# Softmax sums from the operation that makes the products, inverted small and spread by transfers; image blocks of the product matrix by transposes

## The chip, the cores and the metric

One of the eight cores of a Trainium2 chip runs the whole program. Its engines work side by side and meet only at semaphores: TensorE (PE in the profile; PEld is its weight load), VectorE (DVE), ScalarE (ACT), GpSimd (POOL) and SyncE (SP), which here issues most of the transfers. The metric is the device time of one execution in microseconds (us). The kernel before takes 3166.66 us, the median of three runs from 3163.76 to 3177.85.

## The reference

64 images of 96x96 are cut into 36 patches each and embedded, a class token is put in front (37 rows), and 128 text rows are put behind: 165 rows of width 256 for each batch element. Attention over them has 16 heads of width 16 and keeps, in every row of scores, only the 49 largest. A mixture of 64 experts (8 chosen for each token, at most 128 tokens each) and a shared expert follow. The part that the change touches:

```python
scores = jnp.einsum('bhid,bhjd->bhij', q, k) * scale
topk_scores, indices = jax.lax.top_k(scores, topk)
masked = jnp.full_like(scores, -jnp.inf)
masked = masked.at[bi, hi, ti, indices].set(topk_scores)
attn = jax.nn.softmax(masked, axis=-1)
out = jnp.einsum('bhij,bhjd->bhid', attn, v)
```

## The kernel before, in words

Everything is fp32. For one batch element, "the batch" below, the 16 heads of 165 rows each are laid one behind the other as 2640 rows of scores, in 21 tiles of 128 rows by 165 columns (`NT` = 21; tile 10 is shared by the two halves of the heads). `S` holds the negated scores, `E` their exponentials, and `PR`, the products, is `E` where a score is among the 49 largest of its row (its threshold is `TV`) and zero elsewhere.

The program is written out in full (no loop): `batches` calls each engine's `iteration(i, r)` for i from -1 to 66, and in one iteration four batches are in flight. Batch i+1 is embedded, normalised and projected (`front_...`). Batch i has its scores made on PE (`scores`), copied by DVE (`take`), exponentiated and counted by ACT (`exps`, `count`), 42 counts in all. Batch i-1 has its thresholds found by DVE and POOL and then its 21 products made by DVE (`mask`, in the order `MORDER`, in pieces of two or three tiles). Batch i-2 has its products transposed by PE (`transposes`, six pieces) and copied out of PSUM by ACT (`transposed`, into `PTT` for the 128 text columns and `PTI` for the 37 image columns), and then `context`, the output projection and a layer norm. Batch i-3 has shared expert, routing and storing. The order of the calls in each engine's `iteration` is the order of its queue; nothing else sets it. Below, an iteration is taken to begin with DVE's first `take(i, r, 0)` (line L1045).

The softmax is divided late. `context(i-2, r, "sums")` multiplies the transposed products by matrices of ones (`ONESZ`, `ONESH`), so that each row's sum of products stands in all 16 rows of its head in PSUM bank `bY`; `context(i-2, r, "values")` multiplies them by the values into `bX`, both on L1672. An fp32 matmul shows as two passes in the trace, a transpose as one, so each of the two takes 64 passes of 165 columns. DVE inverts all of `bY`, 128x330 (`RD`, L1242), and multiplies `bX` by it (`CT`, L1247). PE then makes the first scores of batch i+1 (`scores(i+1, 0)`, L1630), projects `CT` (`back_proj`, L1681), and DVE adds that to the input (`HM`, L1251). The rest of batch i-2's layer norm and the last five products of batch i-1 end DVE's iteration.

The image columns of the products are transposed in pairs of tiles: tile p goes to partitions 0 to 36 of PSUM bank `bI` by a transpose (L1649, one pass), tile 10+p to partitions 64 to 100 by a matmul with the identity (L1650, which also holds both of its passes).

SP's queue in an iteration: the rows of batch i-3 for the experts (`store_x`, two transfers, which wait for DVE's L1312), its output (`store_out`, two), the 16 transfers of 16x165 that spread the queries of batch i+1 on the diagonals of `QA` and `QB` (`diagonal`, L415; they wait for the last scores of batch i, `scores(i, 6)`), then text and image rows of batch i+2, and a small one. `scores(i+1, 0)` waits for all 16 (`s_diag`) and for `KZ` from POOL.

After the last batch comes a phase of its own, from about 2876 us of the span, in which the 64 experts run; the change doesn't touch it.

## Time and profile before

| | |
|---|---|
| median of three runs | 3166.66 us (3163.76 to 3177.85) |
| profiled execution | 3176.11 us, its span 3174.4 us |
| busy: PE, PEld | 2639.3 us (83%), 2095.4 us (66%) |
| busy: DVE, ACT, POOL | 2587.3 us (82%), 2483.8 us (78%), 2209.5 us (70%) |
| chain that ended last, by engine | PE 34%, ACT 24%, DVE 16%, issue 8%, POOL 6%, DMA 6% |
| its longest lines | PE L1672 9%, ACT L857 7%, ACT L845 7%, DVE L1237 5% |
| `RECIPROCAL RD` (L1242) | 142.1 us busy in 64, 2221 ns each, 82.2 us idle before them |

The profile is one execution; its own time is 9.5 us above the median. No engine is busy all the time and three are busy for about four fifths of it, so shares of busy time don't say what bounds the kernel: the waits between the engines, iteration by iteration, do. "Idle before" is what an engine stood still just before a group, and the name behind it the one that came last by the profile.

### The profile page before, as it was taken

Reading aid. Unit: us, or ns where it says so; the run is one execution under the profiler, and the core shown is the slowest. Engines: PE = TensorE matmul, PEld = TensorE weight load, DVE = VectorE, ACT = ScalarE, POOL = GpSimd, SP = SyncE. Lnnn points to the kernel's source line nnn. Section 1 sums busy time; section 2 is a strip of 40 time slices with the busy share of each in tenths; the row PEclk is TensorE's granted clock in tenths of the full one; section 3 lists DMA queues with packets and bytes.
Section 4 is the critical chain, followed back from the end, with each engine's and each line's share of the span. In section 5 each row is a group of like instructions: output and inputs, shape, how many; then the busy total and the mean of one; then the engine's idle time right before and its main releaser. Section 6 shows DMA issues by size and latency. Waiting matters only on the chain.

```text
span 3174.4 us, 81801 instructions
## 1 busy us (share of the span) xinstructions
PE 2639.3 (83%) x21905; PEld 2095.4 (66%) x21905; DVE 2587.3 (82%) x11585; ACT 2483.8 (78%) x11137; POOL 2209.5 (70%) x4328
## 2 busy tenths in 40 slices
PE   4588988888888888898888888888888888774887
PEld 3466766767666666676666666766667676544776
DVE  1698888989889898998898899989989988842444
ACT  2998988989888898898898898988888888811111
POOL 3457777777777777777777777777777777635665
PEclk8799999999999999999899999999999999876998
DMA  2001011000000100000000010001000000005886
GB/s 61 11 24 23 15 24 24 20 22 20 23 20 19 24 20 23 23 20 22 21 20 23 20 24 23 19 20 24 20 22 20 23 18 16 14 11 133 225 216 148
DMA packets 184208, 119.02 MB, mean 37 GB/s; under 512 B 100304, under 2 KB 175244, under 8 KB 183724
## 3 DMA queue, kind: packets, MB, share of 16 engines
q1 hardware_dynamic: 149356, 94.33, 10.9%
q0 software_dynamic: 34368, 19.34, 3.9%
q8 instruction: 168, 2.75, 0.4%
q14 instruction: 316, 2.59, 0.3%
HBM read 66.81 MB, written 33.40 MB: 32 GB/s over the span
## 4 chain that ended last, share of the span: by engine, by line
PE 34%; ACT 24%; DVE 16%; issue 8%; POOL 6%; DMA 6%; another core or an unknown queue 4%; SPq 1%; DVEq 0%; POOLq 0%; ACTq 0%
PE bank L1672 9%; ACT JK L857 7%; ACT E L845 7%; DVE PR L1237 5%; DMA out<-E,X 4%; PE bank L1633 3%; PE bank L1601 3%; PE bank L1650 3%; PE bank L1699 3%; ACT PTT L881 2%; DVE RD L1242 2%; ACT JL L870 2%; PE bank L1630 2%; PE bank L1646 2%
## 5 line engine op out<-in xcount | busy, mean ns | idle before, releaser
L857 ACT ACTIVATE JK<-S,thr 128x165 f32<-128x165 f32 x2688 | 1120.5, 422 | 15.8 <-POOL thr L615 8.7
L672 POOL DMA_INDIRECT slot_token<-TOKI,SLOT x512 | 543.2, 1061 | 224.9 <-issue 194.6
L653 POOL TENSOR_SCALAR X<-S,nt 128x165 f32<-128x165 f32 x1344 | 592.5, 460 | 79.4 <-DVE LIST L1120 70.6
L845 ACT ACTIVATE E<-bank,nb 128x165 f32<-128x165 f32 x1344 | 517.8, 407 | 101.4 <-POOL cnt L635 81.5
L857 ACT ACTIVATION_READ_ACCUMULATOR JK<-S,thr 128x1 f32 x2688 | 512.1, 191 | 0.0
L1237 DVE SCALAR_TENSOR_TENSOR PR<-S,TV,E 128x165 f32<-128x165 f32 x1344 | 452.9, 391 | 0.1
L1045 DVE TENSOR_SCALAR_CACHE_REDUCE S<-bank 128x165 f32<-128x165 f32 x1344 | 361.1, 317 | 68.2 <-PE bank L1630 32.6
L1120 DVE MAX8 LIST<-X 128x8 f32<-128x165 f32 x1344 | 350.5, 314 | 6.5 <-DVE X L1110 0.7
L1646 PE MATMUL bank<-IDENT,PR 128*128 128x128 f32 x1344 | 225.2, 285 | 123.9 <-DVEq L1228 67.5
L1110 DVE TENSOR_TENSOR X<-X,flip 128x495 int32<-128x495 int32 x448 | 296.6, 663 | 0.0
L1650 PE MATMUL bank<-IDENT,PR 128*37 128x128 f32 x1408 | 294.9, 292 | 0.0
L1630 PE MATMUL bank<-KZ,QA 128*128 128x165 f32 x1408 | 263.1, 330 | 36.0 <-DMA QB<-QT 23.5
L845 ACT ACTIVATION_READ_ACCUMULATOR E<-bank,nb 128x1 f32 x1344 | 290.7, 216 | 0.0
L1672 PE MATMUL bank<-PTT,ONESZ 128*32 128x165 f32 x2048 | 171.2, 385 | 120.6 <-ACT PTI L886 89.1
L1646 PEld LDWEIGHTS bank<-IDENT,PR 128*128 128x128 f32 x1344 | 155.6, 145 | 170.2 <-DVEq L1228 77.9
L1633 PE MATMUL bank<-KZ,QB 128*128 128x165 f32 x1408 | 264.7, 324 | 0.0
L1630 PEld LDWEIGHTS bank<-KZ,QA 128*128 128x128 f32 x1408 | 215.8, 200 | 64.2 <-issue 27.3
L695 POOL DMA_INDIRECT slot_token<-PACKI,PACK x176 | 193.6, 1100 | 81.2 <-issue 65.6
L870 ACT ACTIVATE JL<-X,tiny 128x165 f32<-128x165 f32 x576 | 241.8, 435 | 5.3 <-POOL X L653 5.3
L1633 PEld LDWEIGHTS bank<-KZ,QB 128*128 128x128 f32 x1408 | 218.5, 199 | 24.3 <-issue 23.9
L881 ACT ACTIVATE PTT<-bank 128x512 f32<-128x512 f32 x320 | 192.2, 601 | 26.6 <-PE bank L1650 14.9
L1242 DVE RECIPROCAL RD<-bank 128x330 f32<-128x330 f32 x64 | 142.1, 2221 | 82.2 <-PE bank L1672 78.7
(214 smaller groups left out, 6780.8 us busy)
## 6 DMA issues: line engine op xcount, KB each, us to landing
S<-in_w_gate SPq DMA_DIRECT2D x64, 192.0 KB
S<-in_w_up SPq DMA_DIRECT2D x64, 192.0 KB
E<-in_w_down SPq DMA_DIRECT2D x64, 192.0 KB
x_rows<-X SPq DMA_DIRECT2D x64, 160.0 KB
H<-in_txt SPq DMA_DIRECT2D x64, 128.0 KB
QA<-QT SPq DMA_DIRECT2D x512, 10.3 KB
QB<-QT SPq DMA_DIRECT2D x512, 10.3 KB
out<-OT SPq DMA_DIRECT2D x64, 128.0 KB
```

The source lines that it names most:

```text
L653: last = pool.tensor_scalar(X[n % DEEP][:, t % GROUP, :], S[r % 2][:, t, :], nt[r % 2][:, t:t + 1], DOWN, ALU.add, ALU.mult)
L672: pool.indirect_dma_start(slot_token, bass.IndirectOffsetOnAxis(SLOT[r % 2][:, 0, k:k + 1], 0), TOKI[r % 2][:, :], None, bounds_check=SLOT ...
L845: act.activation(E[r % 2][:, t, :], chunks(bS[g % 3], GROUP, T)[:, t % GROUP, :], ACT.Exp, bias=nb[:, t:t + 1], scale=-1.0, accum_out=sz[: ...
L857: act.activation(JK[:, t % 4, :], S[r % 2][:, t, :], ACT.Sign, bias=(t0, t1)[n][:, t:t + 1], scale=-1.0, accum_out=(c0, c1)[n][:, t:t + 1] ...
L1045: dve.tensor_scalar(S[r % 2][:, t, :], chunks(bS[g % 3], GROUP, T)[:, t % GROUP, :], 1.0, None, ALU.mult, ALU.min, accum_out=nb[:, t:t + 1 ...
L1120: dve.max(LIST[:, 0, WIN * t:WIN * t + WIN], X[n % DEEP][:, t % GROUP, :]).then_inc(s_list, 1)
L1237: dve.scalar_tensor_tensor(PR[:, t, :], S[r % 2][:, t, :], TV[:, t:t + 1], E[r % 2][:, t, :], ALU.is_le, ALU.mult).then_inc(s_prob, 1)
L1630: last = pe.matmul(o, QA[:, P * t:P * t + P], KZ[:, 0, :], start=True, stop=(t < MIXED))
L1633: last = pe.matmul(o, QB[:, at:at + P], KZ[:, 1, :], start=(t > MIXED), stop=True)
L1646: pe.transpose(bT[:, P * k:P * k + P], PR[:, t, IMG:T], IDENT[:, :])
L1650: last = pe.matmul(bI[UPPER:UPPER + IMG, at:at + P], PR[:, MIXED + p, 0:IMG], IDENT[:, :], start=True, stop=True, skip_group_check=True)
L1672: last = pe.matmul(o[2 * HD * g:2 * HD * (g + 1)], w, p, start=(n == 0), stop=(n == 3), skip_group_check=True)
```

## The change

Four things are changed.

- The sums. `mask` now lets the operation that makes a tile of products also accumulate them along the row (`accum_out=den[:, t:t + 1]`), 21 times in an iteration, and so does the slow path in `general`. The 64 passes of `context("sums")` and the matrices of ones are gone; `context` is now `values` alone.
- The inversion. `RECIPROCAL RD` over 128x330 is gone; `inverse(i-2)` inverts `den`, 128x21, on DVE one iteration later than the products were made, behind the first three `take` operations.
- The spreading. PE transposes `inv` to 21x128 (`turned`, ahead of its first `transposes`), ACT copies that to `LINE` (`line`, ahead of its first `exps`), SP stores `LINE` in DRAM (`file_inverses`, first in its iteration), and eight transfers of 16x2x165 (`spread_inverses`, between `store_x` and `store_out`) bring it back as `RD`, each head's line on its 16 partitions. `CT` is made from that `RD`.
- The image blocks. For p from 1 to 10 the matmul with the identity is a transpose of 101 columns, whose last 37 land in partitions 64 to 100; the transpose of tile p then overwrites partitions 0 to 36. For p = 0 it stays a matmul.

Counts of semaphores (`BP` 9 to 8, `BD` 27 to 26, and every wait on them) are renumbered for the operations that are gone.

The diff, cut to its core; what is left out is renumbering and the removed matrices of ones:

```diff
@@ -82,6 +82,7 @@
 
         x_rows = nc.dram_tensor("x_rows", (tokens + CAP, XW), fp32).ap()
         slot_token = nc.dram_tensor("slot_token", (SLOTS, 1), i32).ap()
+        inverses = nc.dram_tensor("inverses", (NT, P), fp32).ap()
 
 
...
@@ -270,8 +272,9 @@
         s_tr, TR_N = sem("s_tr"), len(QUADS)
         s_trt, s_tri = sem("s_trt"), sem("s_tri")
         TRI_N = -(-PAIRS // 4)
-        s_bp, BP = sem("s_bp"), 9
-        s_bd, BD = sem("s_bd"), 27
+        s_bp, BP = sem("s_bp"), 8
+        s_inv, s_turned, s_line, s_filed, s_rd = [sem(what) for what in ("s_inv", "s_turned", "s_line", "s_filed", "s_rd")]
+        s_bd, BD = sem("s_bd"), 26
         s_ba, BA = sem("s_ba"), 7
         s_bg, BG = sem("s_bg"), 2
         s_tok, s_ptok = sem("s_tok"), sem("s_ptok")
...
@@ -414,21 +417,35 @@
                     p = HD * (h % HALF)
                     sp.dma_start(dst[p:p + HD, at:at + T], QT[p:p + HD, h // HALF, :]).then_inc(s_diag, 16)
 
+            def file_inverses(b):
+                sp.wait_ge(s_line, b + 1)
+                gated()
+                sp.dma_start(inverses, LINE[:, :]).then_inc(s_filed, 16)
+
+            def spread_inverses(b):
+                sp.wait_ge(s_filed, 16 * (b + 1))
+                gated()
+                ahead(sp, s_bd, BD * (b - 1) + 1, b - 1)
+                gated()
+                rows = inverses.rearrange("t p -> (t p)")[0:ROWS].rearrange("(k h n) -> h k n", k=KC, h=HALF)
+                for h in range(HALF):
+                    sp.dma_start(RD[HD * h:HD * h + HD, :, :], rows[h].partition_broadcast(HD)).then_inc(s_rd, 16)
+
...
@@ -442,8 +459,13 @@
                     load_text(1, 1)
                     load_patches(1)
                     load_image(0, 0)
+                if has(i - 2):
+                    file_inverses(i - 2)
                 if has(i - 3):
                     store_x(i - 3, (r - 3) % RING)
+                if has(i - 2):
+                    spread_inverses(i - 2)
+                if has(i - 3):
                     store_out(i - 3, (r - 3) % RING)
                 if has(i + 1):
                     diagonal(i + 1, 0)
...
@@ -885,17 +897,24 @@
                     at, w = 4 * P * (n // 2), min(4, PAIRS - 4 * (n // 2)) * P
                     act.activation(PTI[0:UPPER + IMG, at:at + w], bI[0:UPPER + IMG, 0:w], ACT.Copy).then_inc(s_tri, 1)
 
+            def line(b):
+
+                act.wait_ge(s_turned, b + 1)
+                if not known(b) or b:
+                    act.wait_ge(s_filed, 16 * b)
+                act.activation(LINE[:, :], bY[0:NT, 3 * P:4 * P], ACT.Copy).then_inc(s_line, 1)
+
             def back_xt(b):
+                act.wait_ge(s_bp, BP * b + 3)
+                act.activation(X2T[:, :, :], chunks(bY, KC, T), ACT.Copy).then_inc(s_ba, 1)
+
...
@@ -905,6 +924,8 @@
                                    accum_out=s8[:, c:c + 1]).then_inc(s_ba, 1)
 
             def iteration(i, r):
+                if has(i - 2):
+                    line(i - 2)
                 if has(i):
                     exps(i, r, 0)
                 if has(i - 3):
...
@@ -1223,7 +1244,8 @@
                             dve.wait_ge(s_slow, n + 2 + k)
                             dve.scalar_tensor_tensor(PR[:, bass.ds(g * GROUP + k, 1), :].rearrange("p a n -> p (a n)"), W[k], GONE,
                                                      E[r % 2][:, bass.ds(g * GROUP + k, 1), :].rearrange("p a n -> p (a n)"),
-                                                     ALU.is_lt, ALU.mult).then_inc(s_slow, 1)
+                                                     ALU.is_lt, ALU.mult,
+                                                     accum_out=den[:, bass.ds(g * GROUP + k, 1)]).then_inc(s_slow, 1)
                         dve.wait_ge(s_slow, n + 1 + 2 * GROUP)
                 dve.sem_inc(s_sure, 1)
 
@@ -1233,30 +1255,35 @@
                     dve.wait_ge(s_sel, SEL * i + 5)
                     dve.wait_ge(s_exp, EX_N * (i + 1))
                     ahead(dve, s_tr, TR_N * i, i - 1)
+                    ahead(dve, s_inv, i, i - 1)
                 for t in MORDER[lo:hi]:
                     dve.scalar_tensor_tensor(PR[:, t, :], S[r % 2][:, t, :], TV[:, t:t + 1], E[r % 2][:, t, :],
-                                             ALU.is_le, ALU.mult).then_inc(s_prob, 1)
-
-            def back_ctx(b, r):
+                                             ALU.is_le, ALU.mult, accum_out=den[:, t:t + 1]).then_inc(s_prob, 1)
+
+            def inverse(b):
+
+                dve.wait_ge(s_sure, b + 1)
+                dve.wait_ge(s_prob, NT * (b + 1))
+                ahead(dve, s_turned, b, b - 1)
+                gated()
+                dve.reciprocal(inv[:, :], den[:, :]).then_inc(s_inv, 1)
+
+            def back_ctx2(b):
+                dve.wait_ge(s_rd, 16 * HALF * (b + 1))
                 dve.wait_ge(s_bp, BP * b + 1)
-                dve.reciprocal(RD[:, :, :], chunks(bY, KC, T)).then_inc(s_bd, 1)
-
-            def back_ctx2(b):
-                dve.wait_ge(s_bd, BD * b + 1)
+                dve.tensor_tensor(CT[:, :, :], chunks(bX, KC, T), RD[:, :, :], ALU.mult).then_inc(s_bd, 1)
+
...
@@ -1353,6 +1380,8 @@
                     front_embed2(0)
                 if has(i):
                     take(i, r, 0)
+                if has(i - 2):
+                    inverse(i - 2)
                 if has(i - 3):
                     back_norm(i - 3, (r - 3) % RING)
                 if has(i):
@@ -1459,8 +1488,6 @@
                     small(i - 1)
                     mask(i - 1, (r - 1) % RING, 4, 6)
                     within(i - 1)
-                if has(i - 2):
-                    back_ctx(i - 2, (r - 2) % RING)
                 if has(i - 1):
                     mask(i - 1, (r - 1) % RING, 6, 8)
                     sure_rows(i - 1)
...
@@ -1646,9 +1674,14 @@
                     pe.transpose(bT[:, P * k:P * k + P], PR[:, t, IMG:T], IDENT[:, :])
                 for p in range(2 * n, min(2 * n + 2, PAIRS)):
                     at = P * (p % 4)
-                    pe.transpose(bI[0:IMG, at:at + P], PR[:, p, 0:IMG], IDENT[:, :])
-                    last = pe.matmul(bI[UPPER:UPPER + IMG, at:at + P], PR[:, MIXED + p, 0:IMG], IDENT[:, :],
-                                     start=True, stop=True, skip_group_check=True)
+                    if p == 0:
+                        pe.matmul(bI[UPPER:UPPER + IMG, at:at + P], PR[:, MIXED, 0:IMG], IDENT[:, :],
+                                  start=True, stop=True, skip_group_check=True)
+                    else:
+
+                        hi = (MIXED + p) * T + IMG
+                        pe.transpose(bI[0:UPPER + IMG, at:at + P], rows[:, hi - UPPER - IMG:hi], IDENT[:, :])
+                    last = pe.transpose(bI[0:IMG, at:at + P], PR[:, p, 0:IMG], IDENT[:, :])
                 last.then_inc(s_tr, 1)
 
             def sure(i):
@@ -1656,25 +1689,30 @@
                 pe.wait_ge(s_sel, SEL * i + 12)
                 pe.matmul(bT[0:1, 0:1], okc[:, :], ONES[:, 0:1], start=True, stop=True).then_inc(s_flag, 1)
 
-            def context(i, r, what):
-                if what == "sums":
-                    pe.wait_ge(s_trt, TR_N * (i + 1))
-                    pe.wait_ge(s_tri, TRI_N * (i + 1))
-                    ahead(pe, s_bd, BD * i, i - 1)
+            def turned(b):
+
+                pe.wait_ge(s_inv, b + 1)
+                if not known(b) or b >= 2:
+                    pe.wait_ge(s_bd, BD * (b - 2) + 20)
+                pe.transpose(bY[0:NT, 3 * P:4 * P], inv[:, :], IDENT[:, :]).then_inc(s_turned, 1)
+
+            def values(i, r):
+                pe.wait_ge(s_trt, TR_N * (i + 1))
+                pe.wait_ge(s_tri, TRI_N * (i + 1))
+                ahead(pe, s_bd, BD * (i - 1) + 11, i - 1)
                 for hf in range(KC):
-                    o = chunks(bX if what == "values" else bY, KC, T)[:, hf, :]
+                    o = chunks(bX, KC, T)[:, hf, :]
                     skip = MIXED * P * hf
                     for n, (a, c) in enumerate(((0, 0), (0, 1), (1, 0), (1, 1))):
                         for g in range(4):
                             h = HALF * hf + 2 * g + a
                             p = PTT[:, T * h:T * h + T] if c == 0 else PTI[:, T * h - skip:T * h - skip + T]
-                            w = VZ[r][:, c, 2 * HD * h:2 * HD * (h + 1)] if what == "values" else (ONESZ, ONESH[hf])[c][:, a, :]
-                            last = pe.matmul(o[2 * HD * g:2 * HD * (g + 1)], w, p, start=(n == 0), stop=(n == 3),
-                                             skip_group_check=True)
+                            last = pe.matmul(o[2 * HD * g:2 * HD * (g + 1)], VZ[r][:, c, 2 * HD * h:2 * HD * (h + 1)], p,
+                                             start=(n == 0), stop=(n == 3), skip_group_check=True)
                 last.then_inc(s_bp, 1)
 
             def back_proj(b):
-                pe.wait_ge(s_bd, BD * b + 2)
+                pe.wait_ge(s_bd, BD * b + 1)
                 for c in range(2):
                     lo = IMG if c == 0 else 0
                     for k in range(KC):
@@ -1683,7 +1721,8 @@
                 last.then_inc(s_bp, 1)
 
             def back_xt(b, r):
-                pe.wait_ge(s_bd, BD * b + 9)
+                ahead(pe, s_line, b + 2, b if not known(b) or b + 1 < n_batch else -1)
+                pe.wait_ge(s_bd, BD * b + 8)
                 for c in range(2):
                     n, lo, hi = parts(c)
                     for k in range(KC):
...
@@ -1733,6 +1772,7 @@
                     front_embed(0)
                     front_embed(1)
                 if has(i - 2):
+                    turned(i - 2)
                     transposes(i - 2, 0)
                 if has(i - 3):
                     back_xt(i - 3, (r - 3) % RING)
@@ -1770,8 +1810,7 @@
                     front_v(i + 1)
                 if has(i - 2):
                     transposes(i - 2, 5)
-                    context(i - 2, (r - 2) % RING, "sums")
-                    context(i - 2, (r - 2) % RING, "values")
+                    values(i - 2, (r - 2) % RING)
                 if has(i + 1):
                     scores(i + 1, 0)
                 if has(i - 2):
```

In all rows below, a name in front of `<-` is what the instruction writes, and the number at the front its source line, which the change moves by some 20 to 40. On SP's queue, one iteration from `store_x` to the last of the diagonal transfers, before:

```order
L426 DMA x_rows<-X 128x320 [waits s_bd]
L427 DMA x_rows<-X 37x320
L420 DMA out<-OT 128x256 [waits s_bd]
L421 DMA out<-OT 37x256
L415 DMA QA<-QT 16x165 [waits s_fa,s_score]
L415 DMA QA<-QT 16x165 x7
L415 DMA QB<-QT 16x165 [waits s_fa,s_score]
L415 DMA QB<-QT 16x165 x7
```

and after:

```order
L423 DMA inverses<-LINE 21x128 [waits s_line]
L443 DMA x_rows<-X 128x320 [waits s_bd]
L444 DMA x_rows<-X 37x320
L432 DMA RD<-inverses 16x2x165 [waits s_filed,s_bd]
L432 DMA RD<-inverses 16x2x165 x7
L437 DMA out<-OT 128x256 [waits s_bd]
L438 DMA out<-OT 37x256
L418 DMA QA<-QT 16x165 [waits s_fa,s_score]
L418 DMA QA<-QT 16x165 x7
L418 DMA QB<-QT 16x165 [waits s_fa,s_score]
L418 DMA QB<-QT 16x165 x7
```

A store of the line of inverses stands ahead of `store_x`, and eight transfers to `RD` stand between `store_x` and `store_out`, so ahead of the sixteen to `QA` and `QB`.

On ACT's queue, the end of the counts of one iteration and the start of the next, before:

```order
L857 ACTIVATE JK,cnt<-S,thr 128x165 [waits s_cnt]
L857 ACTIVATE JK,cnt<-S,thr 128x165
L857 ACTIVATE JK,cnt<-S,thr 128x165 [waits s_cnt]
L845 ACTIVATE E,sz<-bank,nb 128x165 [waits s_take,s_prob,s_up]
L845 ACTIVATE E,sz<-bank,nb 128x165 x2
L890 ACTIVATE X2T<-bank 128x330 [waits s_bp]
```

and after:

```order
L869 ACTIVATE JK,cnt<-S,thr 128x165
L869 ACTIVATE JK,cnt<-S,thr 128x165 [waits s_cnt]
L905 ACTIVATE LINE<-bank 21x128 [waits s_filed,s_turned]
L857 ACTIVATE E,sz<-bank,nb 128x165 [waits s_take,s_prob,s_up]
L857 ACTIVATE E,sz<-bank,nb 128x165 x2
L909 ACTIVATE X2T<-bank 128x330 [waits s_bp]
```

The copy to `LINE`, which waits for PE's transpose of the inverses, stands ahead of the first exponentials.

On DVE's queue, from the sixth product of an iteration to the addition of the projection, before:

```order
L1237 SCALAR_TENSOR_TENSOR PR<-S,TV,E 128x165 x2
L1178 SCALAR_TENSOR_TENSOR OK<-ab,GD 128x21 [waits s_sel]
L1242 RECIPROCAL RD<-bank 128x330 [waits s_bp]
L1237 SCALAR_TENSOR_TENSOR PR<-S,TV,E 128x165 x2
L1183 SCALAR_TENSOR_TENSOR OKV,okc<-SP,OK 128x21 [waits s_sel]
L1247 TENSOR_TENSOR CT<-bank,RD 128x330 [waits s_bp,s_bd]
L1237 SCALAR_TENSOR_TENSOR PR<-S,TV,E 128x165 x8
L1251 TENSOR_TENSOR HM<-bank,H 128x512 [waits s_bp]
```

and after:

```order
L1260 SCALAR_TENSOR_TENSOR PR,den<-S,TV,E 128x165 x2
L1199 SCALAR_TENSOR_TENSOR OK<-ab,GD 128x21 [waits s_sel]
L1260 SCALAR_TENSOR_TENSOR PR,den<-S,TV,E 128x165 x2
L1204 SCALAR_TENSOR_TENSOR OKV,okc<-SP,OK 128x21 [waits s_sel]
L1274 TENSOR_TENSOR CT<-bank,RD 128x330 [waits s_bp,s_rd]
L1260 SCALAR_TENSOR_TENSOR PR,den<-S,TV,E 128x165 x8
L1278 TENSOR_TENSOR HM<-bank,H 128x512 [waits s_bp]
```

The inversion of 128x330 between the products is gone, `CT` waits for the transfers (`s_rd`) and for PE, and each product now also writes `den`.

## Rows read from the trace of the kernel before

**Rows 1.** Windows: stretch, its length, busy time (and instructions) of each engine, PEclk, DMA.
```profile
600.00:2600.00 2000.00, 1733.77 (x14919) 1364.32 (x14918) 1802.85 (x8223) 1779.91 (x8064) 1484.11 (x3035) 0.95 0.09 21
```

**Rows 2.** Groups by line and form, 600 to 2600 us: busy us, mean ns | idle before.
```profile
L845 ACT ACTIVATE E<-bank,nb 128x165 f32<-128x165 f32 x985 | 379.7, 408 | 74.5 <-POOL cnt L635 64.2 <-DVE S L1045 5.7 <-POOL nt L637 3.4
...
L1237 DVE SCALAR_TENSOR_TENSOR PR<-S,TV,E 128x165 f32<-128x165 f32 x987 | 334.3, 393 | 0.1
...
L1650 PE MATMUL bank<-IDENT,PR 128*37 128x128 f32 x1034 | 214.2, 289 | 0.0
...
L1242 DVE RECIPROCAL RD<-bank 128x330 f32<-128x330 f32 x47 | 104.4, 2221 | 51.6 <-PE bank L1672 50.0 <-remote 1.3
...
L883 ACT ACTIVATE PTT<-bank 128x128 f32<-128x128 f32 x47 | 13.1, 278 | 4.6 <-PE bank L1650 2.6 <-issue 1.0
```

**Rows 3.** Timeline of DVE, one iteration and the next's start: start, us, what, [idle].
```profile
1104.49 0.33 DVE L1045 TENSOR_SCALAR_CACHE_REDUCE S<-bank 128x165 f32<-128x165 f32 x1 [0.26 <-DVE PR L1237]
...
1111.25 0.50 DVE L1276 SCALAR_TENSOR_TENSOR TH<-TH,bank 96x330 f32<-96x330 f32 x1 [0.99 <-ACT TH L894]
...
1137.09 2.22 DVE L1242 RECIPROCAL RD<-bank 128x330 f32<-128x330 f32 x1 [1.21 <-PE bank L1672]
...
1140.90 0.50 DVE L1247 TENSOR_TENSOR CT<-bank,RD 128x330 f32<-128x330 f32 x1 [0.93 <-PE bank L1672]
...
1143.73 0.69 DVE L1251 TENSOR_TENSOR HM<-bank,H 128x512 f32<-128x512 f32 x1
...
1147.09 0.33 DVE L1045 TENSOR_SCALAR_CACHE_REDUCE S<-bank 128x165 f32<-128x165 f32 x1 [0.26 <-DVE PR L1237]
```

**Rows 4.** Timeline of SP's queue, the same iteration: start, us, transfer.
```profile
1122.59 0.33 SPq L426 DMA_DIRECT2D x_rows<-X  x1
...
1123.77 0.30 SPq L421 DMA_DIRECT2D out<-OT  x1
1124.97 4.98 SPq L415 DMA_DIRECT2D QA<-QT  x8
1130.13 5.30 SPq L415 DMA_DIRECT2D QB<-QT  x8
```

**Rows 5.** Timeline of PE, the same iteration, from the sums to the projection.
```profile
1132.94 0.49 PE L1672 MATMUL bank<-PTT,ONESZ 128*32 128x165 f32 x8 [2.44 <-ACT PTI L886]
...
1139.77 0.30 PE L1672 MATMUL bank<-PTI,VZ 128*32 128x165 f32 x1 [0.24 <-issue]
1140.00 1.39 PE L1630 MATMUL bank<-KZ,QA 128*128 128x165 f32 x6
1141.46 1.99 PE L1681 MATMUL bank<-WO,CT 128*128 128x256 f32 x8
```

**Rows 6.** Timeline of ACT, the same iteration: PTI, last count, next iteration's first exponential.
```profile
1132.36 0.48 ACT L886 ACTIVATE PTI<-bank 101x384 f32<-101x384 f32 x1
...
1146.57 0.19 ACT L857 ACTIVATION_READ_ACCUMULATOR JK<-S,thr 128x1 f32 x1
1148.05 0.40 ACT L845 ACTIVATE E<-bank,nb 128x165 f32<-128x165 f32 x1 [1.29 <-POOL cnt L635]
```

**Rows 7.** Timeline of SP at the start: a broadcast of one DRAM row to partitions.
```profile
13.05 0.30 SPq L370 DMA_DIRECT2D BT<-in_b_tok  x1
```

**Rows 8.** Timeline of SP's queue: diagonal transfers of an early iteration.
```profile
277.58 6.63 SPq L415 DMA_DIRECT2D QB<-QT  x7
```

**Rows 9.** Timeline of PE: the scores that waited for them.
```profile
285.52 1.11 PE L1630 MATMUL bank<-KZ,QA 128*128 128x165 f32 x6 [1.79 <-DMA QB<-QT]
```

**Rows 10.** One line's instructions, L1183, with accumulator: ns min/median/max.
```profile
L1183 DVE SCALAR_TENSOR_TENSOR OKV<-SP,OK x64: 165/174/204, 123.5 to 2807.5; 128x21 f32<-128x21 f32 x64
```

**Rows 11.** The same view of L1178, without accumulator.
```profile
L1178 DVE SCALAR_TENSOR_TENSOR OK<-ab,GD x64: 165/173/307, 122.8 to 2798.2; 128x21 f32<-128x21 f32 x64
```

**Rows 12.** Timeline of DVE: the accumulator's read and the next operation.
```profile
123.63 0.08 DVE L1183 DVE_READ_ACCUMULATOR OKV<-SP,OK 128x1 f32 x1
123.63 2.49 DVE L1237 SCALAR_TENSOR_TENSOR PR<-S,TV,E 128x165 f32<-128x165 f32 x8
```

74 lines of the change are left out of this document (32 added, 42 removed).

## The prediction

> **What bounds the kernel now.** I read the windows first. Between 600 and 2600 us DVE is busy 1803, ACT 1780 and PE 1734 of 2000 us [rows 1], and `RECIPROCAL RD`, once in each iteration, stands there 47 times [rows 2]: an iteration takes 2000/47 = 42.6 us, in which DVE works 38.4, ACT 37.9 and PE 36.9. No engine is full; each stands still about 4 to 5 us because it waits for another. So I looked for the waits in the groups by line, and then put one iteration of average length in order of time: it begins at 1104.49, the next at 1147.09, 42.60 us later [rows 3]. The reader is to see four things in it.
>
> Its end is a chain. ACT's copy to `PTI` ends at 1132.84 [rows 6]; PE starts the sums at 1132.94; DVE has waited 1.21 us when it can invert them at 1137.09 [rows 3, 5]. `CT` waits another 0.93 and starts at 1140.90; the projection follows at 1141.46; `HM` starts at 1143.73 without a wait, and the next iteration 3.36 us after it [rows 3, 5].
>
> ACT is almost as long. It has its last count ready at 1146.76, waits 1.29 us and starts the first exponentials at 1148.05, 0.96 us after DVE's new iteration began [rows 3, 6]. The name behind that wait is POOL's, but what ends last there is DVE's `take`, whose three operations fill just this time. ACT's own round is therefore 42.60 - 1.29 = 41.31 us. Over 47 iterations it waits 74.5 us there, 1.6 each [rows 2].
>
> In mid-iteration DVE waits for ACT: 0.99 us for `TH` [rows 3]. What ACT does later, DVE does later.
>
> SP sends `store_x` and `store_out` from 1122.59 to 1124.07, waits 0.90 us for the last scores, and sends the sixteen diagonal transfers from 1124.97 to 1135.43, 10.46 us [rows 4]. A last one lands about 1.3 us after its issue: in an early iteration they ended at 284.21 and the scores that waited for them started at 285.52 [rows 8, 9]. Here that is 1136.7, and PE wants them at 1140.00 [rows 5]: 3.3 us to spare.
>
> **The change, step by step, in that iteration.**
>
> DVE's work. Out goes the inversion, 2.14 us to the next start (2.22 less the overlap that successive DVE rows show). In come 21 accumulations. The one product operation with an accumulator in this trace takes 174 ns against 173 for its like without, and the operation behind its accumulator's read starts with that read [rows 10, 11, 12]; lower bound 0, upper bound the read counted in full, 21 x 0.08 = 1.7 us. I take 0.015 each, 0.3 us, since the row shows an overlap. The small inversion has no row: 21/330 of 2.22 us is 0.14, plus the fixed part that the 174 ns of a 21-element operation show: 0.3 us. Work falls by 1.5 us.
>
> The Trainium skill ("Vector Engine (DVE) Microarchitecture Reference", section 7, Points that are easy to get wrong) says that an `S2S2D2_STT` operation with two SBUF sources that aren't bf16 runs at half throughput, as no read port is left for the accumulator. If the products were such operations, it is the rival "half speed" below; rows 10 and 11 speak against it, since 21 elements more would show.
>
> The start of an iteration. The inversion stands behind the first three `take`, so it ends some 1.05 us into the iteration; PE's transpose of it takes about 0.3 (a pass there is 289 ns), ACT's copy 0.2 to 0.28 (a 128x128 copy is 278) [rows 2]. ACT's first exponential then starts 1.75 us into the iteration, where it started at 0.96. PE's first transposes are held back too, and with them `X2T` and `TH`: I take the shift of ACT, and through the wait for `TH` of DVE and SP, as 0.95 us. What is queued behind ACT's copy is its whole iteration.
>
> SP's queue. The store of `LINE` goes out early and meets nothing. The eight transfers to `RD` don't: they stand ahead of the diagonal ones. Their issue has no row. The nearest is a broadcast from DRAM to partitions, 0.30 us [rows 7]; the other end is the diagonal transfer of the same 16 partitions, 4.98/8 = 0.62 [rows 4], which goes from SBUF to SBUF. I take the broadcast and a gap, 0.35, so 2.8 us, and keep 5.0. SP is then ready for the diagonals at 1124.07 + 0.95 + 2.8 = 1127.8, they end at 1138.3 and land at 1139.6. `RD` itself lands before 1130 and is hidden.
>
> The tail. Values alone start at 1132.94 + 0.95 = 1133.9. Sums took 4.1 us and values 2.9; PE has stood still just before, and I give the values the pace of the sums, so they end at 1138.0. DVE was ready for the inversion at 1137.09 - 1.21 = 1135.88, and two products and a small one, 0.74 us (what is left between 1137.09 and 1140.90 less 2.14 and the wait of 0.93), lead to `CT`: 1135.88 + 0.95 + 0.74 = 1137.6, so it hardly waits; `CT` and eight products take 2.83 (1140.90 to 1143.73) and 0.2 for the accumulators, and it is ready for `HM` at 1141.0 [rows 3]. But PE's next scores need the diagonals: 1139.6, where they started at 1140.00. They take 0.95 (six passes in 1.11 [rows 9], less the overlap with what follows) and the projection 1.9 (1.99 [rows 5], likewise): `HM` at 1142.5, after 1.5 us of waiting, where it was at 1143.73. With five products at 0.015 each behind it, the next iteration starts 1.1 us earlier: 41.5 us.
>
> ACT's round. 41.31 + 0.2 for the copy + 0.15 because PE's transposes come later relative to it = 41.7 us. The ten image blocks lose one of three passes each, some 0.1 to 0.2 us each on PE (a pass of 128 columns at 1.2 to 2.4 GHz). PE is behind no wait that lasts, so I count them 0; if every short wait of ACT for PE profited, it would be 0.3 us an iteration.
>
> The sum. The two rounds, 41.5 and 41.7, are almost equal, and each varies, so that the later one decides each time; I add 0.15 and get 41.85, a gain of 0.75 us. In some 60 iterations all four batches are in flight: 45 us. The profiled execution's own time 3176.11 becomes 3131; the median shown is 9.5 below that execution, so **3122 us**.
>
> **Rivals.**
>
> *SP decides.* If a transfer to `RD` costs what a diagonal one costs, 0.62, the eight take 5.0 us, the diagonals land at 1141.8, `HM` starts at 1144.7 and the iteration gets 1.1 us longer than before: +65 us, 3230. For it: same partitions, same queue. Against: the DRAM row [rows 7] and those of SP's stores, 0.33 and 0.30 [rows 4]. It decides from 0.50 us each, where the new round equals 42.6.
>
> *ACT alone decides.* If the eight cost 0.30 or less and the image blocks shorten ACT's short waits, the round is 41.31 + 0.2 - 0.3 = 41.2: 1.4 x 60 = 84 us, 3083. For it: PE loses 64 of its passes in an iteration and ten more.
>
> *Nothing to be seen.* The shift at the start is not 0.95 but 1.6 (each hand-over from DVE to PE to ACT 0.2 dearer); the diagonals are then 0.65 later and ACT's round too: 42.3 to 42.5, within 16 us of before. For it: three engines in a row at a place where ACT already waits.
>
> *Half speed.* Each product costs its 165 elements again, 0.17 us: 3.6 us in an iteration. Eight of them, behind `CT`, use up the 1.5 us wait at `HM`, and the five behind it are all path: the first six and the two ahead of `CT` delay it by 1.4 - 0.4 = 1.0, the eight by 1.4, so `HM` at 1143.4, the next start 0.9 later still: +0.5 us, 30 us slower, 3197.
>
> That the change doesn't do what it says can be left out, as far as the order of the queues tells: the sums' passes are gone.
>
> **How the numbers follow.** Forecast 0.45; ACT alone 0.15; nothing to be seen 0.17; SP decides 0.18; half speed 0.05. A difference of 0.5%, 16 us, is about what a measurement can tell. The forecast's own range, with the transfers at 0.30 to 0.42 us and 0 to 0.3 for the image blocks, is 3090 to 3150. Faster: the forecast and ACT alone, 0.60. Same: 0.18. Slower: 0.22. The range from 3078 to 3205 takes in ACT alone and half speed, and leaves out the far part of SP's case and little below.
>
> **What would show each step right or wrong.** Right: in the groups, the product operation still near 390 ns with 21 more reads of the accumulator in an iteration; `CT` waiting a few tenths; a new wait of 1 to 2 us of DVE at `HM` and of PE at the first scores of batch i+1, the latter released by the transfers to `QB`; ACT's wait ahead of `LINE` and the exponentials together under 1 us; SP's rows to `RD` near 0.3 us. Wrong: rows to `RD` of 0.6 us (SP decides), products above 500 ns (half speed), no wait for `QB` at all (ACT alone), or ACT standing still over 1.5 us ahead of `LINE`.

## The result, and the profile after

The changed kernel takes 3258.47 us (median of 10 runs, 3247.38 to 3266.59), the kernel before 3175.62 beside it (3163.76 to 3190.79): ratio 1.0259, 95% interval 1.0237 to 1.0281. It is 83 us slower where 45 faster were forecast. The span of its profiled execution is 3255.9 us.

I read the same views as of before. First the window that answers to [rows 1] (columns as there):

```profile
600.00:2600.00 2000.00, 1496.05 (x11059) 1263.26 (x11059) 1647.49 (x8869) 1712.16 (x7818) 1412.56 (x2925) 0.88 0.11 25
```

All four engines work less than before, DVE 1647 instead of 1803 us, PE 1496 instead of 1734, and the window holds 46 iterations instead of 47. Work fell, waiting grew. PEclk is 0.88 where it was 0.95. Then the groups by line of that window:

```profile
L1260 DVE SCALAR_TENSOR_TENSOR PR<-S,TV,E 128x165 f32<-128x165 f32 x953 | 329.8, 393 | 0.2
...
L1657 PE MATMUL bank<-KZ,QA 128*128 128x165 f32 x1008 | 221.1, 371 | 200.2 <-DMA QB<-QT 194.3 <-issue 6.0
...
L1719 PE MATMUL bank<-WO,CT 128*128 128x256 f32 x368 | 150.8, 584 | 0.0
...
L1684 PE MATMUL bank<-IDENT,PR 128*37 128x128 f32 x495 | 125.8, 278 | 0.0
...
L1683 PE MATMUL bank<-IDENT,PR 128*101 128x128 f32 x450 | 113.7, 274 | 0.0
...
L1260 DVE DVE_READ_ACCUMULATOR PR<-S,TV,E 128x1 f32 x953 | 74.5, 78 | 0.0
...
L1278 DVE TENSOR_TENSOR HM<-bank,H 128x512 f32<-128x512 f32 x46 | 31.8, 691 | 246.6 <-PE bank L1719 246.6
...
L1274 DVE TENSOR_TENSOR CT<-bank,RD 128x330 f32<-128x330 f32 x45 | 22.2, 494 | 4.8 <-PE bank L1710 4.1 <-issue 0.3
...
L1269 DVE RECIPROCAL inv<-den 128x21 f32<-128x21 f32 x46 | 13.1, 285 | 0.0
...
L905 ACT ACTIVATE LINE<-bank 21x128 f32<-21x128 f32 x46 | 12.2, 266 | 193.6 <-PE bank L1697 193.6
```

The products (L1260) take 393 ns with their accumulator, as in [rows 2] without; from the start of one to the start of the next it is 0.31 us in the median, before 0.30. New are three waits, all once in an iteration: DVE at `HM` 246.6/46 = 5.4 us, PE at the first scores 194.3/46 = 4.2 us for the transfers to `QB`, ACT at `LINE` 193.6/46 = 4.2. And the projection (L1719, 8 passes in an iteration) takes 584 ns a pass where it took 390; in the iteration of [rows 5] the 8 took 1.99 us together.

One iteration in order of time, from 1273.34 to 1317.60 (44.26 us; over 57 iterations the mean is 44.14, before 42.65). SP's queue, start and length first:

```profile
1290.87 0.35 SPq L443 DMA_DIRECT2D x_rows<-X  x1
...
1291.73 3.66 SPq L432 DMA_DIRECT2D RD<-inverses  x8
...
1295.90 0.30 SPq L438 DMA_DIRECT2D out<-OT  x1
1296.42 5.21 SPq L418 DMA_DIRECT2D QA<-QT  x8
1301.81 5.55 SPq L418 DMA_DIRECT2D QB<-QT  x8
```

The spreading transfers take 3.66/8 = 0.46 us each. The diagonals start 23.1 us into the iteration; before it was 20.5 [rows 4]. PE and DVE:

```profile
1301.15 0.78 PE L1710 MATMUL bank<-PTT,VZ 128*32 128x165 f32 x8 [2.75 <-ACT PTT L895]
...
1304.49 0.47 PE L1710 MATMUL bank<-PTI,VZ 128*32 128x165 f32 x8
1308.72 2.02 PE L1657 MATMUL bank<-KZ,QA 128*128 128x165 f32 x6 [3.76 <-DMA QB<-QT]
1310.53 3.62 PE L1719 MATMUL bank<-WO,CT 128*128 128x256 f32 x8
```

```profile
1305.09 0.50 DVE L1274 TENSOR_TENSOR CT<-bank,RD 128x330 f32<-128x330 f32 x1
...
1314.19 0.69 DVE L1278 TENSOR_TENSOR HM<-bank,H 128x512 f32<-128x512 f32 x1 [5.98 <-PE bank L1719]
...
1317.60 0.33 DVE L1066 TENSOR_SCALAR_CACHE_REDUCE S<-bank 128x165 f32<-128x165 f32 x1 [0.26 <-DVE PR L1260]
```

The products without the sums end at 1304.96, PE waits 3.76 us for the diagonals, and then six passes of scores fill 1.81 us until the projection starts, and the projection 3.62. DVE has been ready for `HM` since 1308.21 and starts it at 1314.19; the next iteration follows 3.41 us later, as before. Below is the granted clock in these stretches (column PEclk, behind POOL's). First of before, in the iteration of [rows 5]: the sums, the values, then scores and projection:

```profile
1132.90:1137.00 4.10, 4.06 (x69) 4.06 (x73) 2.91 (x15) 4.10 (x21) 3.27 (x7) 0.59 0.08 17
1137.00:1139.90 2.90, 2.66 (x66) 2.13 (x57) 2.81 (x4) 2.81 (x13) 2.00 (x3) 1.00 0.01 0
1140.00:1143.50 3.50, 3.30 (x17) 2.40 (x16) 2.60 (x9) 3.50 (x19) 2.52 (x5) 1.00 0.04 7
```

and of after, products, then scores and projection:

```profile
1301.10:1305.20 4.10, 3.81 (x64) 3.03 (x64) 4.03 (x28) 4.10 (x21) 3.16 (x7) 0.65 0.09 19
1308.70:1314.20 5.50, 5.48 (x16) 4.23 (x17) 0.01 (x1) 5.50 (x28) 2.61 (x5) 0.50 0.01 0
```

The reader is to see two things. Before, the work after the scores' start runs at 1.00, that is 2.4 GHz; after, at 0.50, 1.2 GHz. And the sums that the change took away had been the slow part: they ran at 0.59 on average, behind PE's wait of 2.44 us for `PTI`, and the values behind them at 1.00. The change removed the sums; the values now start slowly (0.65), then comes a wait, and behind it the clock is low.

Positions below are means over the same 57 iterations in each run, in which all four batches are in flight, in us from the iteration's first `take`:

| | before | after | transfers first (e1) | wide filler (e13) |
|---|---|---|---|---|
| `store_x` sent | 17.9 | 17.9 | 19.7 | 18.6 |
| diagonals, first and end of last issue | 20.1, 30.7 | 23.5, 34.2 | 21.4, 32.5 | 24.3, 34.9 |
| PE waits for them | 0.0 | 4.4 | 0.7 | 0.8 |
| first scores start | 34.8 | 35.6 | 34.4 | 36.5 |
| projection, length | 2.0 | 3.3 | 2.1 | 2.0 |
| `HM` starts | 39.3 | 40.7 | 37.9 | 39.5 |
| iteration | 42.65 | 44.14 | 41.60 | 42.97 |

1.49 us more in some 60 iterations is 89 us; measured are 83.

### The profile page after: what moved, and what is told of

The parts are those of the page before. It is cut to its first block and busy times, and to the rows that moved or that the text cites. A ratio compares the mean times of both kernels' runs of the same rounds, so it can differ in the third digit from the quotient of the medians.

```text
span 3255.9 us, 75002 instructions
## 1 busy us (share of the span) xinstructions
PE 2385.4 (73%) x17233; PEld 2018.2 (62%) x17233; DVE 2463.2 (76%) x12929; ACT 2479.0 (76%) x11201; POOL 2185.1 (67%) x4319
## 5 line engine op out<-in xcount | busy, mean ns | idle before, releaser
L684 POOL DMA_INDIRECT slot_token<-TOKI,SLOT x512 | 533.0, 1041 | 222.5 <-issue 201.5
L1657 PE MATMUL bank<-KZ,QA 128*128 128x165 f32 x1408 | 312.0, 374 | 293.0 <-DMA QB<-QT 275.3
L1260 DVE SCALAR_TENSOR_TENSOR PR<-S,TV,E 128x165 f32<-128x165 f32 x1344 | 464.5, 393 | 0.2
L1657 PEld LDWEIGHTS bank<-KZ,QA 128*128 128x128 f32 x1408 | 256.3, 233 | 324.1 <-DMA QB<-QT 298.6
L1278 DVE TENSOR_TENSOR HM<-bank,H 128x512 f32<-128x512 f32 x64 | 44.3, 691 | 329.0 <-PE bank L1719 318.0
L1710 PE MATMUL bank<-PTT,VZ 128*32 128x165 f32 x2048 | 179.5, 395 | 125.5 <-ACT PTT L895 106.6
L707 POOL DMA_INDIRECT slot_token<-PACKI,PACK x176 | 194.3, 1104 | 80.9 <-issue 65.6
L1660 PE MATMUL bank<-KZ,QB 128*128 128x165 f32 x1408 | 247.6, 311 | 0.0
L905 ACT ACTIVATE LINE<-bank 21x128 f32<-21x128 f32 x64 | 17.0, 266 | 273.6 <-PE bank L1697 273.5
L1719 PE MATMUL bank<-WO,CT 128*128 128x256 f32 x512 | 209.9, 584 | 5.1 <-DVE CT L1274 5.1
```

The costliest lines, as they stand in the source:

```text
L684: pool.indirect_dma_start(slot_token, bass.IndirectOffsetOnAxis(SLOT[r % 2][:, 0, k:k + 1], 0), TOKI[r % 2][:, :], None, bounds_check=SLOT ...
L1260: dve.scalar_tensor_tensor(PR[:, t, :], S[r % 2][:, t, :], TV[:, t:t + 1], E[r % 2][:, t, :], ALU.is_le, ALU.mult, accum_out=den[:, t:t + ...
L1657: last = pe.matmul(o, QA[:, P * t:P * t + P], KZ[:, 0, :], start=True, stop=(t < MIXED))
L1660: last = pe.matmul(o, QB[:, at:at + P], KZ[:, 1, :], start=(t > MIXED), stop=True)
```

## The experiments

Theory 1: the spreading transfers delay the diagonals; PE waits, its clock is low behind that wait, and scores and projection, ahead of `HM`, take 2.2 us longer (5.05 us from the first scores to the end of the projection, where 2.85 were forecast). Theory 2: the diagonals' lateness alone costs the time, and the clock nothing. Theory 3: the cost is in the inverse, its transposition and its copy ahead of the first exponentials. Ratios are to the kernel before, measured beside each run, with 95% intervals. `...` in a cut of code or rows marks what is left out.

### e1: the transfers ahead of store_x

```diff
+                if has(i - 2):
+                    spread_inverses(i - 2)
                 if has(i - 3):
                     store_x(i - 3, (r - 3) % RING)
-                if has(i - 2):
-                    spread_inverses(i - 2)
-                if has(i - 3):
                     store_out(i - 3, (r - 3) % RING)
```

> The changed kernel with its eight spreading transfers ahead of store_x on SP instead of between store_x and store_out; nothing else moves. Theory 1 (late diagonals, then a slow TensorE): in the changed kernel the diagonals start 3.5 us later (23.5 us into an iteration, before 20.1), TensorE waits 4.4 us for them, and does the scores and the projection behind that wait at 1.2 GHz. Here they start near 20.1 again and land near 32.1, TensorE waits under 1 us and keeps its clock; an iteration takes 41.7 to 42.2 us (changed kernel 44.14), and the whole some 3110 to 3140 us. Theory 2 (late diagonals alone, the clock is no part of it): the same here. Theory 3 (the chain inverse, transposition, copy ahead of the first exponentials costs the time): nothing changes, 3250 to 3265.

3099.35 us, ratio 0.9773 (0.9727 to 0.9819), 159 us below the changed kernel. SP in an iteration that starts at 1162.94, and the projection and `HM` by line:

```profile
1166.83 3.58 SPq L432 DMA_DIRECT2D RD<-inverses  x8
1182.53 0.34 SPq L443 DMA_DIRECT2D x_rows<-X  x1
...
1183.73 0.31 SPq L438 DMA_DIRECT2D out<-OT  x1
1184.24 5.59 SPq L418 DMA_DIRECT2D QA<-QT  x8
```

```profile
L1718 PE MATMUL bank<-WO,CT 128*128 128x256 f32 x384 | 98.9, 404 | 1.4 <-DVE CT L1273 1.3
...
L1277 DVE TENSOR_TENSOR HM<-bank,H 128x512 f32<-128x512 f32 x48 | 32.9, 686 | 15.8 <-PE bank L1718 15.3 <-issue 0.3
```

The same eight transfers now go out while SP has nothing else to do, 15 us before `store_x`. The projection is back at 404 ns a pass, and `HM` waits 0.3 us on average. Theory 3 falls as the cause of the loss: inverse, transposition and copy are all still there. (ACT is later for it all the same: its first exponential starts 2.2 us into an iteration, before 1.0.) Theories 1 and 2 both stand, and the gain is larger than expected: 41.60 us an iteration.

### e4: no transfers

```diff
-                    file_inverses(i - 2)
...
-                    spread_inverses(i - 2)
...
+            const(pool.memset(RD[:, :, :], 1.0))
```

> The changed kernel with RD a tile of ones, and so without the transfer that files the inverses and the eight that spread them (the output is not normalised); inversion, transposition and LINE stay. Theories 1 and 2: as the run with the transfers moved ahead of store_x, 41.6 to 42.1 us an iteration and 3105 to 3135 us. Theory 3: 3250 to 3265. The difference between this run and the one with the transfers first is what the transfers cost in a place where SP is free: under 10 us by theories 1 and 2.

3105.43 us, ratio 0.9786 (0.974 to 0.9832). This kernel leaves out the store of the inverses and the eight transfers, so its output is not normalised. Without any of them it is no faster than e1 with all of them in the early place (41.76 us an iteration, there 41.60). It is their position in SP's queue that costs, not that they exist.

### e2: the transfers added to the kernel before

```diff
+                if has(i - 2):
+                    spread_unread(i - 2)
```

`spread_unread` sends eight transfers of the same shape, from `txt` in DRAM to a tile that nothing reads, between `store_x` and `store_out`.

> The kernel before with eight more transfers of the same shape (DRAM to 16 x 2 x 165, unread) between store_x and store_out on SP. Theory 1: the sums and products keep TensorE busy until 34.86 us into the iteration, the diagonals land near 35.6, so it waits 0.7 us at full clock; the projection starts at 36.8 as before, because it waited 0.9 us for CT anyway: 0 to +15 us, 3175 to 3190. Theory 2 says the same for the landing. A rival, by which eight transfers on SP cost their 3.6 us an iteration wherever they stand: some +80 to +200 us, over 3250. Theory 3: no change.

3209.18 us, ratio 1.0134 (1.0077 to 1.0191): +42 us, where theory 1 gave 0 to 15 and the rival 80 to 200. By line, projection, `HM` and `CT`:

```profile
L1694 PE MATMUL bank<-WO,CT 128*128 128x256 f32 x368 | 108.4, 447 | 6.5 <-DVE CT L1260 6.0 <-issue 0.4
...
L1264 DVE TENSOR_TENSOR HM<-bank,H 128x512 f32<-128x512 f32 x46 | 31.6, 687 | 36.0 <-PE bank L1694 36.0
...
L1260 DVE TENSOR_TENSOR CT<-bank,RD 128x330 f32<-128x330 f32 x46 | 23.0, 501 | 50.2 <-remote 33.4 <-PE bank L1685 15.7 <-issue 1.1
```

I had the mechanism and not the size. PE waits 1.5 us on average and not 0.7, its projection then takes 447 ns a pass instead of 390, and `HM` waits 0.8 us. The iteration is 43.2 us. The diagonals end as late as in the changed kernel (last issue over at 34.2 us in both), yet the iteration is 0.9 us shorter: the sums covered most of the delay, but not all. By iterations the two parts show: the 40 whose projection took under 2.0 us are 43.0 us long, the 17 others 43.8, against 42.65 before.

### e3, e5, e9: unread products that keep TensorE busy

By "products" these runs mean those of the values, `values(i-2)`. e3 puts a second, unread set ahead of the real one, e5 one behind its release, e9 two behind it. In e5, e9 and e13 ACT's first copies to `PTT` and to the values' tile wait for the end of the filler:

```diff
-                for hf in range(KC):
-                    o = chunks(bX, KC, T)[:, hf, :]
+                for bank in (bY, bX):            # e3
+                    for hf in range(KC):
+                        o = chunks(bank, KC, T)[:, hf, :]
...
                 last.then_inc(s_bp, 1)           # e5; in e9 the loop runs twice
+                ahead(pe, s_bd, BD * i, i - 1)
+                for hf in range(KC):
+                    o = chunks(bY, KC, T)[:, hf, :]
...
+                last.then_inc(s_more, 1)
```

> The changed kernel with the products done twice, first into the unread bank bY, where the sums stood: TensorE gets back the 3.4 us of work that the change took from it, and nothing else moves; the diagonals stay late. Theory 1: TensorE is busy from 27.2 to about 34.2, waits 1.4 us instead of 4.4, is at 2.4 GHz when the diagonals land at 35.6, and ends the projection at 38.5 instead of 40.7; HM comes 2.1 us earlier, an iteration takes 42.0 to 42.4 and the whole 3130 to 3160 us, faster than the changed kernel by some 100 us although it does more. Theory 2 (the clock is no part): 3255 or more, since the scores and the projection take as long as in the changed kernel. Theory 3: 3258, no change.

> The changed kernel with the products done a second time behind their release, into the unread bank bY: in the run with them done twice ahead of it, TensorE kept its clock, but CT came 3.6 us later and the vector engine waited there, which hid the answer. Now CT starts at 32.3 us as in the changed kernel and the repetition lies in TensorE's wait of 4.4 us. Theory 1 (late diagonals, then a slow TensorE): scores and projection behind the diagonals take some 3.0 us instead of 5.05, the projection ends at 38.7 and an iteration takes 42.1 to 42.6 us (changed kernel 44.14): 3130 to 3170 us, although 32 matmuls an iteration are added. Theory 2 (the clock is no part of it): projection at 40.7, 44.1 us and 3250 to 3275.

> The changed kernel with the products repeated twice more behind their release, unread, where the run before repeated them once and left TensorE waiting over 2.5 us in half of the iterations (those took 44 to 46 us, with the projection in 2.8 to 3.4 us; the 19 without a wait took 42.7, with the projection in 1.9). Theory 1 (the slow clock behind a long wait): now few iterations wait long, the projection takes 2.0 to 2.4 us on average, and the whole comes to 3170 to 3210 us, under the 3229 with one repetition and under the 3258 of the changed kernel, though TensorE does still more. Theory 2 (the clock is no part of it; one repetition helped by chance): 3229 to 3290.

e3: 3281.59 us, ratio 1.0345 (1.0285 to 1.0404). e5: 3229.34, ratio 1.0189 (1.0161 to 1.0216). e9: 3345.34, ratio 1.0536 (1.0509 to 1.0563). All three came out slower than theory 1 gave, e3 and e9 slower than the changed kernel too. Projection and the wait beside it, of e3 and then of e9:

```profile
L1720 PE MATMUL bank<-WO,CT 128*128 128x256 f32 x360 | 114.6, 476 | 6.4 <-DVE CT L1274 6.3
...
L1274 DVE TENSOR_TENSOR CT<-bank,RD 128x330 f32<-128x330 f32 x45 | 22.6, 502 | 137.5 <-PE bank L1711 64.3 <-remote 54.0 <-issue 19.2
```

```profile
L1732 PE MATMUL bank<-WO,CT 128*128 128x256 f32 x352 | 84.5, 383 | 0.0
...
L1279 DVE TENSOR_TENSOR HM<-bank,H 128x512 f32<-128x512 f32 x44 | 30.4, 692 | 271.5 <-PE bank L1732 255.3 <-issue 16.2
```

In e3 the real products come last, `CT` waits 3.1 us for them and the eight operations of DVE behind `CT` move too: that hides any gain. In e9 the projection runs at 383 ns a pass, under 2.0 us for its eight passes in 54 of 57 iterations, but the scores start only at 39.1 us, when the filler ends. The last diagonal was issued by 34.9; with the 1.4 us that it takes in the changed kernel from there to the scores, the filler ends some 2.8 us too late. It is simply long, and 1.4 us of it are gaps between instructions that the profile calls "issue". So e9 shows the clock and not its worth. e5 was split within one execution: in 28 iterations the projection took under 2.0 us, PE's wait was 0.7 us on average and the iteration 42.5; in the other 29 the wait was 3.1 us and the iteration 45.1. That speaks for theory 1, but those 29 are also later in other things (scores at 36.9 us, in the 28 at 36.2), so a filler of fewer instructions, and of the right length, was needed.

### e13: a filler that ends as the diagonals land

```diff
                 last.then_inc(s_bp, 1)
+                ahead(pe, s_bd, BD * i, i - 1)
+                for _ in range(4):
+                    last = pe.matmul(bY[:, 0:4 * P], IDENT[:, :], PTT[:, 0:4 * P], start=True, stop=True)
+                last.then_inc(s_more, 1)
```

> The changed kernel with four unread matmuls of 512 columns behind the products (some 0.9 us each at 2.4 GHz, worked out from the projection's 0.24 us for a pass of 256 columns), which end near 35.4 us, when the diagonals land at 35.6. The repeated products kept TensorE's clock too, but ended after the diagonals (with two repetitions at 39.1 us on average), which hid what the clock gives. Theory 1 (the slow clock behind the wait costs 2.2 us an iteration): scores and projection take 2.9 us instead of 5.05, the projection ends near 38.7, an iteration takes 42.0 to 42.6 and the whole 3130 to 3165 us, under the kernel before. Theory 2 (the lateness of the diagonals is the cost, the slow clock is not on the path): 3229 or more.

3193.79 us (median of 10), ratio 1.0034 (1.0011 to 1.0057). PE in an iteration that starts at 1328.47, and the clock from the scores on:

```profile
1359.96 3.70 PE L1716 MATMUL bank<-PTT,IDENT 128*128 128x512 f32 x8
1364.97 1.11 PE L1658 MATMUL bank<-KZ,QA 128*128 128x165 f32 x6 [1.30 <-DMA QB<-QT]
1365.91 1.89 PE L1724 MATMUL bank<-WO,CT 128*128 128x256 f32 x8
```

```profile
1364.90:1370.30 5.40, 4.83 (x28) 4.06 (x28) 2.46 (x13) 4.75 (x24) 2.63 (x6) 1.00 0.09 25
```

The filler takes 3.7 us, PE waits 1.3 us, and scores and projection take 2.8 us at full clock where they took 5.4 in the iteration of the changed kernel; over the 57 iterations it is 2.98 us and 5.05. The diagonals are as late as in the changed kernel, even 0.7 us later. Doing 3.7 us of useless work in each iteration takes the ratio from 1.0259 to 1.0034: 2.2 points (each ratio known to some 0.2), some 70 us. By iterations it is 44.14 - 42.97 = 1.17 us. So the clock is a cost of its own, and theory 2, by which it costs nothing, falls.

It is not the whole cost. Measured from e1, where the diagonals are early, their late place costs 44.14 - 41.60 = 2.54 us an iteration. 1.17 of it goes with the filler, and 1.37 stay (42.97 - 41.60): the lateness itself, and whatever the filler costs.

The expected 3130 to 3165 was missed because of the 2.07 us that scores and projection gain only 1.17 reach the end: the scores start 0.9 us later, at 36.5, as `store_x` and the diagonals come 0.7 us later again. A part of that is the clock once more, now at the start of the iteration, behind PE's wait for the inverse. PE's first four transposes, in the changed kernel and in e13:

```profile
1274.64 0.63 PE L1674 MATMUL bank<-IDENT,PR 128*128 128x128 f32 x4
...
1329.78 1.08 PE L1675 MATMUL bank<-IDENT,PR 128*128 128x128 f32 x4
```

and the clock in the stretch that begins with them:

```profile
1274.60:1276.50 1.90, 1.90 (x15) 1.32 (x14) 1.74 (x10) 1.39 (x7) 1.90 (x6) 1.00 0.03 7
...
1329.60:1333.00 3.40, 3.40 (x15) 2.19 (x15) 1.96 (x10) 1.39 (x7) 2.26 (x6) 0.51 0.21 38
```

ACT's copy to `LINE` comes as early in both (1.4 us into an iteration), but its copy to `X2T`, which waits for PE, starts at 3.8 us in e13 and at 3.4 in the changed kernel. In the 26 iterations of e13 with a mean clock under 0.75 between the inverse's transposition and that copy it starts at 4.3 us, in the 26 with 0.9 or more at 3.3; the changed kernel has only 7 iterations of the first kind. Why the clock is low there more often was not tested.

### e6: the projection ahead of the scores

```diff
-                if has(i + 1):
-                    scores(i + 1, 0)
                 if has(i - 2):
                     back_proj(i - 2)
+                if has(i + 1):
+                    scores(i + 1, 0)
```

> The changed kernel with the projection ahead of scores(i+1,0) on TensorE; the spreading transfers stay between the stores, the diagonals stay late. Theory 1 in full (the late diagonals cost time because the projection, and so HM, is queued behind the scores that wait for them): the projection runs at 33.1 to 35.5 us, HM does not wait, an iteration takes 41.7 to 42.2 us and the whole 3105 to 3135. Rival: the first exponentials, which need scores(i+1,0), set the round and not HM: the gain is under 20 us, 3240 to 3260.

3094.81 us, ratio 0.9754 (0.9726 to 0.9782), faster than expected, with the transfers left where the change put them. PE in an iteration that starts at 1284.55, and both lines over the window:

```profile
1318.96 3.47 PE L1719 MATMUL bank<-WO,CT 128*128 128x256 f32 x8 [2.10 <-issue]
1322.27 1.00 PE L1657 MATMUL bank<-KZ,QA 128*128 128x165 f32 x6
```

```profile
L1719 PE MATMUL bank<-WO,CT 128*128 128x256 f32 x384 | 136.9, 519 | 93.0 <-DVE CT L1274 67.8 <-issue 25.2
...
L1278 DVE TENSOR_TENSOR HM<-bank,H 128x512 f32<-128x512 f32 x48 | 33.0, 687 | 28.1 <-PE bank L1719 17.8 <-issue 10.2
```

The projection is still slow on average, 519 ns a pass: in 31 of 57 iterations its eight passes took 2.6 to 3.8 us, in the other 26 they took 2.0. Yet those 31 iterations are no longer than the 26 (41.5 and 41.7 us). The projection no longer waits for the diagonals, and DVE waits 0.6 us for it at `HM` where it waited 5.4. A low clock is only a cost where the slowed work is the last to arrive.

### e10: two transfers instead of eight

```diff
...
-                for h in range(HALF):
-                    sp.dma_start(RD[HD * h:HD * h + HD, :, :], rows[h].partition_broadcast(HD)).then_inc(s_rd, 16)
...
+                for k in range(KC):
+                    sp.dma_start(RD[:, k, :], rows[k].to_broadcast([HALF, HD, T])).then_inc(s_rd, 16)
```

> The changed kernel with the spreading done by two transfers of 128 partitions (8 head rows, each to 16 partitions) instead of eight of 16 partitions, at the same place between the stores. If SP pays for each transfer and not for its bytes: 2 x 0.45 us instead of 3.6, diagonals from 20.9 us, landing near 33, TensorE waits 1.5 to 2 us, an iteration takes 41.7 to 42.3 us and the whole 3105 to 3140. If SP pays for the rows and partitions (each of the two costs four times as much): no change, 3250 to 3265.

3129.57 us, ratio 0.9853 (0.9821 to 0.9885), as the case expected in which SP pays for each transfer and not for its size. SP:

```profile
521.11 1.32 SPq L432 DMA_DIRECT2D RD<-inverses  x2
...
523.58 4.92 SPq L418 DMA_DIRECT2D QA<-QT  x8
```

A transfer of 128 partitions takes 0.66 us to issue, one of 16 took 0.46: two cost 1.3 us and eight 3.7, for the same bytes. The execution is split as e5's: 32 iterations with a projection under 2.0 us after a wait of 0.6 take 40.8 us, 25 with a slower one after a wait of 2.8 take 43.9. The longer wait goes with the lower clock; the two groups of waits overlap only between 1.1 and 1.3 us.

### e8 and e11: the image blocks

```diff
-                    pe.transpose(bI[0:IMG, at:at + P], PR[:, p, 0:IMG], IDENT[:, :])
-                    last = pe.matmul(bI[UPPER:UPPER + IMG, at:at + P], PR[:, MIXED + p, 0:IMG], IDENT[:, :],
-                                     start=True, stop=True, skip_group_check=True)
...
+                        pe.transpose(bI[0:UPPER + IMG, at:at + P], rows[:, hi - UPPER - IMG:hi], IDENT[:, :])
+                    last = pe.transpose(bI[0:IMG, at:at + P], PR[:, p, 0:IMG], IDENT[:, :])
```

The `...` stands for the condition that leaves p = 0 a matmul. e8 does this in the kernel before and nothing else, e11 undoes it in the changed kernel.

> The kernel before with only the image blocks done by transposes of 101 columns of weights instead of matmuls of 37. Theory 1 puts nothing of the change's time here: one more TensorE form at 274 against 276 ns, within 10 us of the kernel before (3165 to 3180). A rival, that the wider weight loads hold up the transposes and with them PTT on the scalar engine: 3190 or more.

> The changed kernel with the image blocks done as before (matmuls of 37 columns). Alone, the transposes made the kernel before 0.6% faster, by ending PTI 0.5 us earlier. Here TensorE waits 4.4 us for the diagonals, which SP sets from 17.9 us on, so what TensorE does before that is hidden: 3255 to 3275 us. If the last scores of the batch, 1.3 us later on TensorE, hold up the diagonals too, or the diagonals' place is set by the scalar engine's shift of 0.65 us: 3280 to 3320.

e8: 3150.25 us (median of 10), ratio 0.9939 (0.992 to 0.9959). e11: 3317.67, ratio 1.0456 (1.0428 to 1.0484). e8 is faster than expected, e11 is its second case: this part of the change gains 20 us alone and 59 us in the changed kernel. In e11 `store_x` goes out at 18.9 us and the diagonals end at 35.2, each 1.0 us later than in the changed kernel. I had thought SP's start hidden, and it is not: the delay of ACT at the start of the iteration is passed on to SP, and in the changed kernel the image blocks cancel it. In the kernel before, where there is no such delay, they leave `store_x` where it was (17.9 us in e8). Through which wait they give back a whole microsecond was not traced.

### e7, e12, e14: the best version

e7 has both moves (e1's and e6's diffs), e12 with it the copy to `LINE` behind the first three exponentials, e14 is e7 with e10's two transfers:

```diff
-                if has(i - 2):
-                    line(i - 2)
                 if has(i):
                     exps(i, r, 0)
+                if has(i - 2):          # e12
+                    line(i - 2)
```

> The two moves together: transfers ahead of store_x, projection ahead of scores(i+1,0). In the run with the transfers first the scalar engine waits 0.2 us at LINE and the vector engine 0.4 us at HM, so little is left to gain: 3085 to 3105 us against 3099. If the projection first makes scores(i+1,0) wait for CT (34.5 us) and so the exponentials, slower than 3099 by up to 40 us.

> Transfers ahead of store_x, projection ahead of scores(i+1,0), and the copy to LINE behind the first three exponentials instead of ahead of them. With the two moves alone 3093 us: the scalar engine, at 1826 of 2000 us, sets the round, and waits 0.33 us at LINE and 0.4 at X2T. If the copy's place costs that wait: 3075 to 3090. If instead X2T, whose transposes wait on TensorE for LINE's bank, comes later by the three exponentials (1.1 us): 3100 to 3130.

> Two spreading transfers of 128 partitions, ahead of store_x, and the projection ahead of scores(i+1,0): what the runs so far point to. The scalar engine sets the round in all versions with early diagonals (1826 of 2000 us), so against the 3093 of the version with eight transfers nothing more is expected: 3085 to 3100 us. If SP's early transfers still held up its loads or stores: up to 15 us less.

e7: 3093.44 us, ratio 0.9753 (0.9721 to 0.9785). e12: 3112.01, ratio 0.9803 (0.9777 to 0.9829). e14: 3097.9, ratio 0.9744 (0.9698 to 0.979). e7's window:

```profile
600.00:2600.00 2000.00, 1563.72 (x11818) 1338.51 (x11820) 1772.68 (x9468) 1826.06 (x8337) 1518.46 (x3114) 0.91 0.11 26
```

ACT works 1826 of 2000 us, more than any other engine; that it now sets the round is likely, and no run tests it. The intervals of e1, e6, e7 and e14 overlap, so none of them is shown to be the best; each is faster than both kernels. e7 is faster than the one before by 2.5% and, by the ratios, than the changed one by 4.9%. e12 came out as its second case: ACT's wait for `X2T`, whose transposes need the bank that `LINE` is copied from, grows from 37.7 to 53.2 us in the window, and the 14.0 us at `LINE` that go don't pay for it. These two nearly balance, so the rest of the difference in the iteration (41.7 us, in e7 41.4) lies elsewhere and was not traced.

## Why the prediction was wrong, step by step

**What held.** The accumulators cost what was forecast: 0.01 us each from one product's start to the next (0.31 us, before 0.30; forecast 0.015), and the rival "half speed" falls. The small inversion took 285 ns (0.3 forecast). The values alone took 4.0 us (4.1). `CT` hardly waits, and DVE is ready for `HM` at 35.3 us (36.5). New waits stand at `HM` and at the scores released by `QB`, as written, but of 5.4 and 4.4 us where 1 to 2 were named. From `HM` to the next iteration it is 3.4 us (3.4). ACT waits 4.2 us ahead of `LINE`, where "over 1.5 us" had been named as a sign of being wrong: by then ACT has done its counts and waits for the late tail.

**Two terms that cancelled.** The shift at the iteration's start was forecast as 0.95 us for ACT and through it for SP, so that `store_x` would go out at 19.1 us (the iteration of [rows 4] has it at 18.1). ACT's first exponential does come 0.6 us later (1.6 us in, before 1.0), but `store_x` goes out at 17.9 as before, 1.2 us earlier than forecast. The image blocks, counted 0, give that back: without them, in e11, it is at 18.9. The other term is the way from `store_x` to the first diagonal: forecast 4.3 us, measured 5.6. A transfer to `RD` takes 0.46 us and not 0.35 (3.64 for the eight instead of 2.8), and what stands around them takes 2.0 us instead of 1.5. The two errors cancel in the changed kernel, by luck: the diagonals ended at 34.2 us (33.8 forecast), and the scores started at 35.6 (35.1). The rival that SP decides, with its 0.62 us for a transfer, had the place and the sign and not the reason: at 0.46 us SP stays under the 0.50 from which it was to decide.

**The step that failed** is "They take 0.95 (...) and the projection 1.9" in the tail: 2.85 us. After the wait that the forecast itself put in front of them they took 5.05. With 35.6 for the scores, 2.85 behind them and 3.4 to the end, the round is 41.9 us; it is 44.1, and the 2.2 us between are the low clock. The 1.9 was read from a row of before in which PE had worked without a break since 1132.94 [rows 5]. The 0.95 was read from a row behind a wait, 1.79 us for `QB` [rows 9], and the row that follows it in the same trace shows the price:

```profile
286.78 3.50 PE L1681 MATMUL bank<-WO,CT 128*128 128x256 f32 x8 [0.16 <-DVE CT L1247]
```

The clock in that stretch is 0.56:

```profile
286.60:290.50 3.90, 3.74 (x12) 2.54 (x12) 3.79 (x10) 3.90 (x21) 3.41 (x4) 0.56 0.03 4
```

This is the one iteration of the 57 of before in which PE waited more than 0.4 us for the diagonals, and the one whose projection is slow. I had given the values the slow pace of the sums because PE had stood still before them, and did not ask the same of the work behind the new wait.

By e13, putting that step right would not have been enough for a gain. This run, in which scores and projection take 2.98 us, has a round of 42.97, still 0.3 us above before: there the scores start at 36.5 and not at 35.1, since `store_x` is later (18.6) and the 5.7 us from it to the diagonals are no longer offset. So the way from `store_x` to the diagonals is a second mis-sized term, 1.4 us short, which the cancelling hid in the changed kernel. (The filler may cost something itself; no run parts the two.) Once the diagonals are early the gain is there: e1 has 1.05 us an iteration, where 0.75 were forecast.

Four things stay open: how the 1.37 us between e13 and e1 divide into the lateness and the cost of the filler; which part of e1's 1.05 us is whose, since ACT, now the longest, has waits that move with the other engines; how the image blocks give back SP's delay; and what makes the gaps in the long stretches of products in e5 and e9.

## What to carry to other kernels

When work is taken from TensorE ahead of a wait, price all that stands behind the wait at the clock that it will find there, from rows that follow a stop, not from rows that follow work. The trace of before may hold an iteration that has the new wait already; here it did. Or put work that has no such wait (here the projection) ahead of the work that has. A small transfer in a queue costs by what stands behind it: moved to where its inputs are ready and the queue is idle, it cost nothing that could be measured, and the number of transfers mattered more than their size. Two parts of a change can cancel: undo each alone before crediting either with nothing.

## What the runs showed of the hardware

- The same eight passes of the projection take 1.89 us at 2.4 GHz and 3.62 at 1.2. In the changed kernel 56 of 57 took longer than 2.0 us, behind waits of 2.7 to 7.9 us; with the wide filler 52 of 57 took 1.89 behind waits of 0 to 2.2.
- Adding 3.7 us of unread matmuls to each iteration made the changed kernel 2.2% faster (ratio 1.0259 to 1.0034).
- The clock fell behind the wait and not with it: in the iteration of [rows 9] the scores right behind 1.79 us of standing still took 1.11 us at a granted clock of 1.00, and the projection behind them 3.50 at 0.56.
- SP's issue of a transfer from DRAM to SBUF took 0.46 us for 16 partitions and 0.66 for 128, of the same tile.
- A transpose of 101 columns of weights took 274 ns, one of 37 took 278, and the matmul that it replaced was two passes of 289 ns (22 in an iteration for 11 blocks in [rows 2]).
- A product follows the one before it after 0.31 us with an accumulator and after 0.30 without (medians of the changed kernel and of the one before). The Trainium skill ("Vector Engine (DVE) Microarchitecture Reference", section 7) says that an `S2S2D2_STT` operation with two SBUF sources that aren't bf16 runs at half throughput. By these rows the accumulator adds 0.01 us to such an operation; whether the 0.30 us already are that half in both kernels, no run here tells.
